# Linear attention: attended units, output projections and the next query and value projections placed among the key features of the following sequence

## The edit

The attended units and output tiles of sequence b-1 move out of b-1's own turn and into that of sequence b. Its key stretch now has 12 items, 8 key pairs and 4 attended units, in the order K A K K A K K A K K A K, and all of them, and the query pairs, take the two pairs of `psF` banks in one rotation. The eight query and value projections of a sequence are made in its own key stretch, two around each attended unit (the first sequence too, which had them ahead of the loop). Output tiles 0 to 3 come after key pairs 5 and 7; tiles 4 to 7 after the first four query pairs, all in bank 1 of `psQ`. Statistics and normalisation of the next sequence move from the key stretch into the query stretch, and the transposes and next key projections to two pairs later. The first sequence is written out ahead of the loop, and the attended units and outputs of the last come behind it.

```diff
-        F_USES = UNITS + 2 * O_UNITS
         PROJ = 12
         SUMS = PAIRS // 2
-        FIRST_USES = PROJ // 2
-        USES = (1 + 4 + BT // 2, 4 + 4 + BT // 2)
         T_USES = HB + 1
-        T_AFTER = {K_PAIRS: 0, K_PAIRS + 3: 1}
-        KEYS_AFTER = {K_PAIRS + 1: 0, K_PAIRS + 2: 1, K_PAIRS + 4: 2, K_PAIRS + 5: 3}
+        FIRST_ITEMS, ITEMS = FEAT_PAIRS, FEAT_PAIRS + O_UNITS
+        K_AT, A_AT = (0, 2, 3, 5, 6, 8, 9, 11), (1, 4, 7, 10)
+        def item(b, p, first):
+            if first:
+                return p
+            return (b - 1) * ITEMS + (FIRST_ITEMS + (K_AT[p] if p < K_PAIRS else p + O_UNITS))
+        item_attended = lambda b, o: (b - 1) * ITEMS + (FIRST_ITEMS + A_AT[o])
+        item_last = lambda o: FIRST_ITEMS + (BATCH - 1) * ITEMS + o
+        KEY_USES = 2
+        FIRST_USES = (4 + 1, 4 + 4)
+        USES = (4 + 2 + 1, 4 + 2 + 4 + 4)
+        REST_AFTER = {0: 0, 2: 2, 4: 4, 6: 6}
+        ATTEND_AFTER = {0: 0, 2: 1, 4: 2, 6: 3}
+        REST_THEN = {0: 1, 2: 3, 4: 5, 6: 7}
+        OUT_AFTER = {5: (0, 1), 7: (2, 3), 8: (4,), 9: (5,), 10: (6,), 11: (7,)}
+        out_bank = lambda t: t % 2 if t < CT else 1
         SUMS_AFTER = {K_PAIRS + 1: 0, K_PAIRS + 2: 1, K_PAIRS + 3: 2, K_PAIRS + 4: 3}
+        T_AFTER = {K_PAIRS + 2: 0, K_PAIRS + 4: 1}
+        KEYS_AFTER = {K_PAIRS + 3: 0, K_PAIRS + 4: 1, K_PAIRS + 5: 2, K_PAIRS + 6: 3}
         KV_AFTER = K_PAIRS + 6
...
+        slot_of = lambda p, r, first: RT2 * ((p if first else K_AT[p] if p < K_PAIRS else p + O_UNITS) % 2) + r
+        attend_banks = lambda at: RT2 * (at % 2)
         def sequences(eng, body):
-            with eng.Fori(0, BATCH - 1) as b:
-                body(b, True)
-            body(BATCH - 1, False)
+            body(0, True, True)
+            with eng.Fori(1, BATCH - 1) as b:
+                body(b, False, True)
+            body(BATCH - 1, False, False)
...
-            def normalise(b, o):
+            def normalise(b, o, bank):
                 n = b * O_UNITS + o
                 h, c = divmod(o, KC)
-                first = (UNITS + 2 * o) % FS
                 dve.wait_ge(z_sum, n + 1)
                 nc.vector.reciprocal(z[:, o % 2, :], z[:, o % 2, :]).then_inc(z_ready, 1)
                 dve.wait_ge(z_ready, n + 1)
                 dve.wait_ge(attended, 2 * n + 2)
-                nc.vector.tensor_tensor(oT[:, c, h * CHUNK:(h + 1) * CHUNK], psF[:, first, :], z[:, o % 2, :], ALU.mult).then_inc(oT_ready, 1)
+                nc.vector.tensor_tensor(oT[:, c, h * CHUNK:(h + 1) * CHUNK], psF[:, bank, :], z[:, o % 2, :], ALU.mult).then_inc(oT_ready, 1)
                 dve.wait_ge(oT_ready, n + 1)
                 dve.sem_inc(psF_free, 2)
...
                 n = b * BT + t
                 dve.wait_ge(out_done, n + 1)
                 dve.wait_ge(delta_free, n + 1)
-                s = t % 2
+                s = out_bank(t)
                 nc.vector.tensor_tensor(delta[:, t % 2], psQ[:, s, 0:DIM], bout[:, :], ALU.add).then_inc(delta_ready, 1)
                 dve.wait_ge(delta_ready, n + 1)
                 dve.sem_inc(slot_free[s], 1)
...
             layer_norm(0, 1)
-            def body(b, more):
-                for u in range(UNITS):
-                    if more and u == 2:
+            def body(b, first, more):
+                for p in range(FEAT_PAIRS):
+                    if more and p == K_PAIRS:
                         norm.statistics(dve, b + 1, 0)
-                    if more and u == RT2 * K_PAIRS - 4:
+                    if more and p == K_PAIRS + 1:
                         dve.wait_ge(norm.rstd_ready, b + 2)
                         layer_norm(b + 1, 0)
-                    if more and u == RT2 * K_PAIRS + 2:
+                    if more and p == K_PAIRS + 2:
                         layer_norm(b + 1, 1)
-                    if u + 1 < UNITS:
-                        negative_part(b, u + 1)
-                    feature(b, u)
-                for o in range(O_UNITS):
-                    normalise(b, o)
-                for t in range(BT):
-                    add_bias(b, t)
+                    negative_part(b, RT2 * p + 1, first)
+                    for r in range(RT2):
+                        feature(b, RT2 * p + r, first)
+                    if not first and p in ATTEND_AFTER:
+                        o = ATTEND_AFTER[p]
+                        normalise(b - 1, o, attend_banks(A_AT[o]))
+                    if not first:
+                        for t in OUT_AFTER.get(p, ()):
+                            add_bias(b - 1, t)
             sequences(dve, body)
+            for o in range(O_UNITS):
+                normalise(BATCH - 1, o, attend_banks(o))
+            for t in range(BT):
+                add_bias(BATCH - 1, t)
...
-            def exponential(b, u):
+            def exponential(b, u, first):
                 n = b * (UNITS // 2) + (u // 2 + 1)
+                p, r = divmod(u, RT2)
                 if on_act(u):
                     act.wait_ge(feat_done, b * UNITS + (u + 1))
                     act.wait_ge(exp_ready, b * UNITS + (u + 1))
-                    nc.scalar.activation(negative[:, u % FS, :], psF[:, u % FS, :], ACT.Relu, scale=-1.0).then_inc(neg_act, 1)
+                    nc.scalar.activation(negative[:, u % FS, :], psF[:, slot_of(p, r, first), :], ACT.Relu, scale=-1.0).then_inc(neg_act, 1)
                     act.wait_ge(neg_act, n)
                 else:
                     act.wait_ge(neg_dve, n)
-                act.wait_ge(psF_free, b * F_USES + (u + 1))
+                if u >= FS:
+                    act.wait_ge(psF_free, 2 * item(b, p - 2, first) + (r + 1 + FS))
+                elif not first:
+                    act.wait_ge(psF_free, 2 * ((b - 1) * ITEMS + (FIRST_ITEMS + p - 2)) + (r + 1 + FS))
                 nc.scalar.activation(exped[:, u % FS, :], negative[:, u % FS, :], ACT.Exp, scale=-1.0 if on_act(u) else 1.0).then_inc(exp_ready, 1)
-            def body(b, more):
+            def copy_rest(b, i):
+                copy_proj(b, len(KEYS) + i, *REST[i], i % 2)
+            def copy_z(b, o, bank):
+                n = b * O_UNITS + o
+                act.wait_ge(attended, 2 * n + 1)
+                nc.scalar.activation(z[:, o % 2, :], psF[:, bank + 1, :], ACT.Copy, bias=Z_EPS).then_inc(z_sum, 1)
+            def body(b, first, more):
                 for p in range(FEAT_PAIRS):
                     for r in range(RT2):
-                        exponential(b, RT2 * p + r)
+                        exponential(b, RT2 * p + r, first)
+                    if p in REST_AFTER:
+                        copy_rest(b, REST_AFTER[p])
+                    if not first and p in ATTEND_AFTER:
+                        o = ATTEND_AFTER[p]
+                        copy_z(b - 1, o, attend_banks(A_AT[o]))
+                    if p in REST_THEN:
+                        copy_rest(b, REST_THEN[p])
                     if more and p in T_AFTER:
                         copy_xT(b + 1, T_AFTER[p])
                     if more and p in KEYS_AFTER:
...
                     if p == KV_AFTER - 1:
                         copy_kvT(b)
                 copy_kv(b)
-                for o in range(O_UNITS):
-                    n = b * O_UNITS + o
-                    act.wait_ge(attended, 2 * n + 1)
-                    nc.scalar.activation(z[:, o % 2, :], psF[:, (UNITS + 2 * o + 1) % FS, :], ACT.Copy, bias=Z_EPS).then_inc(z_sum, 1)
-                    if more:
-                        for i in (2 * o, 2 * o + 1):
-                            copy_proj(b + 1, len(KEYS) + i, *REST[i], i % 2)
             copy_xT(0, 0)
             copy_xT(0, 1)
-            for i, unit in enumerate(KEYS + REST):
+            for i, unit in enumerate(KEYS):
                 copy_proj(0, i, *unit, i % 2)
             sequences(act, body)
+            for o in range(O_UNITS):
+                copy_z(BATCH - 1, o, attend_banks(o))
         @block.tensor
...
-            def features(b, p):
+            def features(b, p, first):
                 rows = [slice(r * R64, (r + 1) * R64) for r in range(RT2)]
-                slots = [(RT2 * p + r) % FS for r in range(RT2)]
-                pe.wait_ge(psF_free, b * F_USES + (RT2 * p + RT2))
+                slots = [slot_of(p, r, first) for r in range(RT2)]
+                pe.wait_ge(psF_free, 2 * item(b, p, first) + RT2)
...
-            def attend(b, o):
+            def attend(b, o, at, bank):
                 h, c = divmod(o, KC)
-                pe.wait_ge(psF_free, b * F_USES + (UNITS + 2 * o + 2 if o else UNITS + FS))
+                pe.wait_ge(psF_free, 2 * at + RT2)
                 for part, left in ((1, k_sum), (0, kv)):
                     for q in range(4):
-                        last = nc.tensor.matmul(psF[q * 32:(q + 1) * 32, (UNITS + 2 * o + part) % FS, :], left[:, c * 4 + q, :],
+                        last = nc.tensor.matmul(psF[q * 32:(q + 1) * 32, bank + part, :], left[:, c * 4 + q, :],
```

(104 more changed lines are left out.)

4 lines of the change are left out of this document (1 added, 3 removed).

## What the kernel has to compute

```python
def _elu1(x):
    return jnp.where(x > 0, x + 1.0, jnp.exp(x))
b, n, d = x.shape                       # 4, 1024, 256
h, hd = (HEADS, HEAD_DIM)               # 16, 16
qkv = x @ w_qkv
q, k, v = jnp.split(qkv, 3, axis=-1)
...
q_proj = _elu1(jnp.einsum('bhnd,hdf->bhnf', q, proj_matrix))
k_proj = _elu1(jnp.einsum('bhnd,hdf->bhnf', k, proj_matrix))
kv = jnp.einsum('bhnf,bhnd->bhfd', k_proj, v)
attn = jnp.einsum('bhnf,bhfd->bhnd', q_proj, kv)
k_sum = k_proj.sum(axis=2)
z = 1.0 / (jnp.einsum('bhnf,bhf->bhn', q_proj, k_sum) + 1e-08)
attn = attn * z[..., None]
out = attn.transpose(0, 2, 1, 3).reshape(b, n, d)
return out @ w_out + b_out
```

## Baseline

| | |
|---|---|
| median of 3 runs | 3551.13 us (3549.49 to 3552.82) |
| the profiled execution's own time | 3552.36 us |
| its span in the profile | 3550.6 us |
| mean granted TensorE clock | 0.94 of full speed |
| TensorE busy, whole span | 3146.5 us (89%) |
| VectorE busy, whole span | 2502.7 us (70%) |
| ScalarE busy, whole span | 2069.2 us (58%) |
| GpSimd busy, whole span | 1104.1 us (31%) |

### Its profile

How to read it: one execution, slowest core, us unless ns; L and a number is a source line. 1 busy time by engine, 2 the same in 40 slices (tenths; PEclk the granted TensorE clock), 3 DMA queues, 4 the chain that set the end, 5 groups by cost and what they waited for, 6 DMA issues and landing times. The chain is left out here.

```text
span 3550.6 us, 110514 instructions
## 1 busy us (share of the span) xinstructions
PE 3146.5 (89%) x44404; PEld 1926.3 (54%) x44404; DVE 2502.7 (70%) x5308; ACT 2069.2 (58%) x3153; POOL 1104.1 (31%) x1378
## 2 busy tenths in 40 slices
PE   3696899999999999999999999999972996788868
PEld 1574555555655555655555565555541774544436
DVE  6512787887688788788888868788856216466677
ACT  2120487887588788667878858787841221245521
POOL 1522333333333333333333333333311434301015
PEclk7698999999999999999999999999985998998889
DMA  4333000000000000000000000000013332000001
GB/s 151 85 82 67 6 3 1 3 1 2 16 4 1 1 3 1 4 15 4 1 1 3 3 3 3 3 1 1 4 57 95 76 64 77 1 1 0 0 1 48
DMA packets 74529, 79.39 MB, mean 22 GB/s; under 512 B 14608, under 2 KB 69312, under 8 KB 74304
## 3 DMA queue, kind: packets, MB, share of 16 engines
q1 hardware_dynamic: 62080, 60.08, 5.4%
q0 software_dynamic: 12288, 17.05, 2.8%
HBM read 51.68 MB, written 29.62 MB: 23 GB/s over the span
## 5 line engine op out<-in xcount | busy, mean ns | idle before, releaser
L1055 PE MATMUL at_logits<-at_k_hi,at_q_hi 128*128 128x512 f16 x2048 | 781.5, 382 | 28.7 <-issue 15.5
L933 ACT ACTIVATE at_p_full<-at_logits,at_nmax,at_iscale 128x1024 f32<-128x1024 f32 x512 | 616.5, 1204 | 302.4 <-DVE at_nmax L669 297.3
L1055 PE MATMUL at_logits<-at_k_lo,at_q_hi 128*128 128x512 f16 x2048 | 776.8, 379 | 0.0
L1055 PE MATMUL at_logits<-at_k_hi,at_q_lo 128*128 128x512 f16 x2048 | 776.7, 379 | 0.0
L874 POOL TENSOR_TENSOR at_q_lo<-at_q_full,at_q_hi 128x256 f16<-128x256 f32 x512 | 343.8, 672 | 1160.4 <-DVE at_q_hi L658 1156.0
L682 DVE SCALAR_TENSOR_TENSOR at_p_lo<-at_p_full,at_rsum,at_p_hi 128x1024 f16<-128x1024 f32 x512 | 656.9, 1283 | 8.3 <-ACT at_p_hi L939 6.8
L939 ACT ACTIVATE at_p_hi<-at_p_full,at_rsum 128x1024 f16<-128x1024 f32 x512 | 597.0, 1166 | 11.9 <-DVE at_rsum L677 11.9
L943 ACT COPY at_a<-at_mixed 128x512 f32 (+1 forms) x1024 | 543.4, 585 | 14.2 <-PE at_mixed L1071 14.2
L664 DVE TENSOR_REDUCE at_top<-at_logits 128x1 f32<-128x512 f32 x512 | 352.9, 689 | 210.6 <-PE at_logits L1055 176.3
L1067 PEld LDWEIGHTS at_mixed<-at_wp_hi,at_p_hi 64*128 64x128 f16 x8192 | 358.3, 95 | 234.3 <-ACT at_a L943 183.8
L1067 PE MATMUL at_mixed<-at_wp_hi,at_p_hi 64*128 64x64 f16 x8192 | 418.7, 191 | 14.3 <-ACT at_a L943 12.7
(11 more groups left out here) (271 smaller groups left out, 4335.0 us busy)
## 6 DMA issues: line engine op xcount, KB each, us to landing
moe_x_wdown<-in_W_down SPq DMA_DIRECT2D x16, 640.0 KB
rows_scratch<-moe_r_rows SPq DMA_DIRECT2D x2, 4224.0 KB, 15.0
moe_x_wup<-in_W_up SPq DMA_DIRECT2D x8, 682.0 KB, 5.1
moe_r_x<-in_x SPq DMA_DIRECT2D x8, 512.0 KB, 9.0
at_x<-x_scratch SPq DMA_DIRECT2D x4, 1024.0 KB, 5.2
x_scratch<-at_x SPq DMA_DIRECT2D x32, 128.0 KB, 1.7
moe_r_x<-x_scratch SPq DMA_DIRECT2D x8, 512.0 KB, 8.6
last_x_residual<-x_scratch SPq DMA_DIRECT2D x8, 512.0 KB, 8.0
```

The lines of the kernel that those rows point to most:

```text
L933: nc.scalar.activation(p_full[:, slot % 2, :], psL[:, slot % 2, :], ACT.Exp, bias=nmax[:, slot:slot + 1], scale=iscale[:, 0:1], accum_out= ...
L1055: last = nc.tensor.matmul(psL[:, slot % 2, keys], left[:, slot, c, :], right[:, c, keys], start=k == 0, stop=k == 5)
```

## Timing with the edit

Run time went down by 0.71%.

The changed kernel took 3526.07 us (3525.34 to 3526.35, 4 runs) beside 3551.47 us of the kernel before on the same chip: a ratio of 0.9929, 95% interval 0.9911 to 0.9946, so 25.4 us less. Its profiled execution took 3525.84 us, with a span of 3524.1 us and a granted clock of 0.947 (before 0.94).

What follows compares the result with a forecast made beforehand. Linear attention alternates between VectorE (key features) and TensorE (query features, attended stretch), with about 14 us of waits per 84.2 us sequence. Savings of 18 (two periods), 8 (last hand-over) and 6 (prologue) sum to 32 us: 3518 us, between 3503 and 3538.

Steps and rivals of the forecast that it cites:

- The key features left TensorE idle, and the attended units, projections and outputs fit there: Merged key stretch: VectorE busy 18.84 of 22.0 us, TensorE 12.09; moved work makes TensorE's load about 8.1 a group, fitting.
- A group of two key pairs and an attended unit takes 9.3 us, paced by VectorE, four of them 38.5 with the start: Merged key stretch: key pairs at 2.06 us each, reciprocal and product about 4.2, hand-over about 1; four groups about 38.5.
- The query stretch takes about 37 us, with bias and statistics ahead of the features on VectorE: Query stretch: gains statistics and four output tiles, bias and statistics before VectorE's feature work, single output bank; about 37 us.
- Two periods save 18 us: Steady sequences of the linear attention: each falls from 84.2 to about 76 us, two periods saving 18.
- The prologue loses 14.5 us, the first feature stretches grow by 8, the last hand-over gives 8 back: 14 in all: Both ends: 14.5 us of projections leave the prologue, feature stretches grow about 8, saving 6; last hand-over saves 8 more.
- The clock: Steady sequence: 84.2 us holds about 14 in which the bounding engine waits, part at a clock of 0.77; no separate saving.
- The strongest way to slower, with each reciprocal exposed on both engines, near 3580: Shared bank pairs: each 3.35 us reciprocal exposed, a sequence takes about 95 us, time ends near 3580; slower 0.04.

## Review

### Why the prediction was right, and which of its steps missed

The main cause first. The change made the program 25.4 us faster (3551.5 to 3526.1) because TensorE, which bounds most of the linear attention, stands still less there and is throttled less for it. In the stage's 359.8 us its idle time fell by 14.8 us, and its busy time by 13.25 us at the same products, as the granted clock went from 0.87 to 0.94. That the clock alone can do the second half was shown by an experiment: the kernel before, in its own order, with 57.6 us of useless products put into TensorE's waits, took 14.1 us less in all and 12.3 less in the stage.

By place, the 28.1 us of the stage are 16.0 in the first sequence up to the end of its query features, 12.3 in the two middle periods (from the key features of the second sequence to those of the fourth), and 0.2 lost in the rest: one attended stretch, the fourth sequence and the end. The idle time fell by 11.5 and 7.0 us in the first two and grew by 3.7 in the rest. In the first sequence the query and value projections used to run ahead of the key features with nothing beside them; now they fill the waits of a key stretch that was 22.0 us long with TensorE busy for 10.7, and is 22.4 us long with TensorE busy for all of it. In the middle, with useless products in the waits of both orders and a granted clock of 1.00 in both, a sequence took 80.9 us in the old order and 76.8 and 77.1 in the new.

The forecast was 3518 us, between 3503 and 3538, and 92% for faster. The direction and the range held; the sum had a gain of 32 us; measured were 25.4, and 28.1 in the stage.

- *The key features left TensorE idle, and the attended units, projections and outputs fit there.* Right. The key stretch and the attended stretch with its outputs took 22.0 and 31.5 us; the merged stretch takes 39 to 41, with TensorE busy for 35 to 37 of it, four of the eight output tiles having gone to the query stretch. The 30.3 us in which key features waited for VectorE are gone from TensorE's waits, and three of four waits for the key and value sums.
- *A group of two key pairs and an attended unit takes 9.3 us, paced by VectorE, four of them 38.5 with the start.* The mechanism is right. With the reciprocal left out, a key stretch of 41.3 us fell to 35.1, all of it TensorE's busy time; in the kernel before, leaving it out changed no sequence but the last. The size was somewhat low: in the third sequence the attended units follow one another at 10.4, 9.0 and 10.7 us. The first of these groups holds a wait of 2.5 us for the release behind a reciprocal. The last holds two output tiles, so that TensorE's own products there take 9.8 us, with 0.9 of waiting for an output bank; the forecast had put TensorE at 8.1 a group, and its 35.3 to 37.0 us in four are 8.8 or more. The stretches took 41.3, 39.9 and 39.0 us.
- *The query stretch takes about 37 us, with bias and statistics ahead of the features on VectorE.* Right in kind and 1 to 2 us low: 38.3 and 38.9 us (30.6 and 33.4 before, the wait for the sums at its end included), with TensorE waiting 4.2 us ahead of output tile 5 for the bias of tile 4. Moving the statistics behind that bias removed the wait there, put one of 5.5 us ahead of tile 6, and made the kernel 13.5 us slower: 6.8 us in the sequences where the statistics were moved, and 5.7 by a lower clock in the last, which has none.
- *Two periods save 18 us.* Mis-sized. The two middle sequences took 84.1 and 86.5 us and take 79.6 and 78.8: 12.3 saved. The forecast set a new period of 76 against one of 84.2, which makes 16.4 for two and not 18, and the new one is about 3 us longer than 76, by the two steps above.
- *The prologue loses 14.5 us, the first feature stretches grow by 8, the last hand-over gives 8 back: 14 in all.* The total is near, 15.8, but by luck: two of its three terms missed, in opposite directions. 15.2 us left the prologue. The feature stretches of the first sequence did not grow; they went from 55.3 to 54.5 us, as the projections fitted into TensorE's waits. And the last part gave nothing back. What was one attended stretch and the last key stretch shrank from 46.8 to 39.0 us, as forecast, but the last query stretch, which now carries four output tiles, grew by 5.2, and the end behind it by 2.8, mostly the waits of 0.6 to 0.7 us ahead of each of the last four output tiles, which share a single bank (2.4 us together). The attended stretch ahead of the last sequence and all behind it took 105.0 us before and take 105.2.
- *The clock.* The forecast noted 0.77 in the key stretch and gave the clock no term of its own. It was in the sum all the same, because the new period was built from VectorE's times and products at full speed and compared with a measured one that held slow ones. So nearly half of what came in the stage, 13.25 of 28.1 us, was products made faster, where the forecast spoke of waits filled. In the two middle sequences 8.8 us can be had by the clock alone (80.9 each with the useless products in the old order), and the changed order gave 12.3.
- *The strongest way to slower, with each reciprocal exposed on both engines, near 3580.* It did not come: TensorE's waits for the release behind a reciprocal sum to 13.9 us in the whole stage, the last sequence's included, ahead of six key pairs and two attended units. They are what is left of it, though. In the kernel before TensorE was what the steady attended stretch went by; now VectorE's 3.35 us reciprocal is on the path in three stretches, and without it the changed kernel takes 29.4 us less where the kernel before takes 12.4 less.

Would moving the projections alone have done it? That kernel took 3536.5 us, 15.1 less than before: the prologue's 14.3 us and about 3 us each from two sequences whose query stretches no longer start at the low clock, less 6.9 in the last. Its second sequence took 84.2 us, unchanged, since the attended units without projections between them wait for VectorE (1.9 and 2.5 us ahead of its third and fourth unit). Running the attended units beside the next key features is worth the rest: 14.2 us of the stage in the traces, 10.4 us of the program by the medians. The difference lies mostly ahead of the stage, which began 5.2 us earlier in the trace with the projections alone; why it did is open.

The Trainium skill, "TensorE: Matmul & The Clock Gate", section "HAM oscillation — how this bites in real kernels", tells of a kernel whose waits throttle the array again and again, so that each next piece of work starts slow. The traces here agree, with waits on VectorE's features and ScalarE's copies in place of a transfer: after 2.2 us of waiting the query features of the third sequence started at 2.08 us for four products, where with the waits filled they took 1.13. Not every wait did this: after 1.4 us, in the second sequence, they took 1.13 without it.

### What to carry to other kernels

When an engine's idle time is priced, price TensorE's clock as a term of its own: compare the busy time of the same products at both levels, and test it by putting useless products in the waits of the old order, which shows in one run how much needs no reordering. When work is moved beside a stretch bound by another engine, add up that engine's in-order chain, releases and small additions included, and leave a margin; here the sum was up to 3 us short on 40. And compare a whole stage's windows, since a shorter stretch can move its wait to the next one, as the statistics did here. Check the terms of a forecast one by one: a total that comes out can hide two misses.

### What the runs showed of the hardware

- The low level of TensorE's clock (1.2 in place of 2.4 GHz, the mean granted clock of 0.67 to 0.82 in three of the key stretches before) came behind waits of only 2 to 5 us, and in two key stretches behind several of under 1 us, and lasted for a different number of products each time, twice into the query stretch: sequences of the same code took 85.7, 84.1 and 86.5 us. With the waits filled they took 80.89, 80.90 and 80.89. So the scatter between sequences of the same code was the clock.
- Adding 57.6 us of products to a stage of 359.8 us made it 12.3 us shorter.
- The last output tiles, which alternate with short waits for the bias, ran at 1.13 us each in the trace of the changed kernel and at about 2.07 in two others with the same order of instructions there, worth 3.8 us over the last four tiles in each.
- VectorE's reciprocal of 128x512 took 3.35 us and the product of the same shape 0.69. The Trainium skill, "VectorE: DVE Perf Modes", section "First, the fixed hardware budget", says that the reciprocal is an iterative divide with a repeat count of 8. The trace fits that with a time 4.9 times the product's, though it does not show how the division runs. The multiplication by one that stood in its place in two runs, from and to the same memory, took 0.43 us.
